# Ten warm-up products instead of thirteen, and one load for the constants, W_q and W_k

**Trace summary.** How to read it: one execution, slowest core, us unless ns; L and a number is a source line. 1 busy time by engine, 2 the same in 40 slices (tenths; PEclk the granted TensorE clock), 3 DMA queues, 4 the chain that set the end, 5 groups by cost and what they waited for, 6 DMA issues and landing times.

```text
span 50.4 us, 868 instructions; the slowest of 8 cores (47.5 to 50.4 us)
## 1 busy us (share of the span) xinstructions
PE 43.1 (85%) x310; PEld 19.9 (39%) x310; DVE 28.5 (57%) x91; ACT 34.6 (69%) x41; POOL 9.6 (19%) x21
## 2 busy tenths in 40 slices
PE   2999996958699999898999995999999999972810
PEld 2999975923206321233111311371721332412500
DVE  0069700699992199999899958100090900059860
ACT  0900416829996189999999999939998999940000
POOL 3968990000006940000000034000000000000000
PEclk9999999999955699999999999999999999999999
DMA  0575700000000000000000000000000000000032
GB/s 0 124 157 98 290 11 0 0 0 0 0 0 0 13 6 0 0 0 0 0 0 0 0 0 0 0 0 0 13 0 0 0 6 0 0 0 0 0 131 77
DMA packets 1156, 1.17 MB, mean 23 GB/s; under 512 B 256, under 2 KB 1024, under 8 KB 1152
## 3 DMA queue, kind: packets, MB, share of 16 engines
q1 hardware_dynamic: 1008, 1.11, 7.9%
q10 hardware_dynamic: 144, 0.01, 0.2%
HBM read 0.86 MB, written 0.26 MB: 22 GB/s over the span
## 4 chain that ended last, share of the span: by engine, by line
PE 58%; ACT 18%; DVE 13%; issue 7%; DVEq 0%; ACTq 0%
PE bank L446 21%; ACT probs L381 15%; PE bank L487 12%; PE bank L427 9%; PE bank L452 7%; PE bank L456 5%; PE bank L475 2%; DVE o_T L733 2%; DVE msa_T L738 2%; DVE q_pair L592 2%; DVE o_T L637 1%; ACT probs L374 1%; ACT zn_T L356 1%; DVE k_hi L600 1%; DVE y_sb L751 1%
## 5 line engine op out<-in xcount | busy, mean ns | idle before, releaser
L381 ACT ACTIVATE probs<-bank 128x1024 f32<-128x1024 f32 x28 | 26.3, 1060 | 1.9 <-PE bank L427 1.9
L446 PE MATMUL bank<-probs,v_sb 128*32 128x512 f32 (+1 forms) x160 | 17.7, 529 | 1.3 <-DVE o_T L637 0.5
L427 PE MATMUL bank<-q_st,k_st 32*128 32x512 f16 x60 | 10.0, 392 | 0.4
L427 PEld LDWEIGHTS bank<-q_st,k_st 32*128 32x128 f16 x60 | 2.6, 91 | 14.8 <-ACT probs L381 11.0
L487 PE MATMUL bank<-const-float32-0.0 128*128 128x128 f32 x26 | 5.9, 427 | 1.0 <-PEq L823 1.0
L487 PEld LDWEIGHTS bank<-const-float32-0.0 128*128 128x128 f32 x26 | 5.6, 331 | 0.9 <-issue 0.9
L446 PEld LDWEIGHTS bank<-probs,v_sb 128*32 128x32 f32 x160 | 3.5, 108 | 6.4 <-issue 3.1
L723 DVE SCALAR_TENSOR_TENSOR ffn<-gate,bank 128x512 f32<-128x512 f32 x1 | 0.7, 687 | 4.8 <-PE bank L456 4.8
L733 DVE STREAM_TRANSPOSE o_T<-bank 128x256 f32<-128x256 f32 x2 | 0.9, 450 | 4.2 <-PE bank L446 4.2
L344 POOL TENSOR_TENSOR k_act<-k_relu 128x512 f32<-128x512 f32 x1 | 1.0, 1040 | 11.6 <-DVE k_relu L718 11.6
L637 DVE STREAM_TRANSPOSE o_T<-bank 128x512 f32<-128x512 f32 x3 | 2.1, 715 | 1.8 <-PE bank L446 1.8
(11 more groups left out here) (70 smaller groups left out, 49.7 us busy)
## 6 DMA issues: line engine op xcount, KB each, us to landing
w_sb<-w_all SPq DMA_DIRECT2D x1, 320.0 KB, 3.1
z_sb<-z SPq DMA_DIRECT2D x2, 128.0 KB, 2.2
out<-y_sb SPq DMA_DIRECT2D x2, 128.0 KB, 1.7
w_sb<-w_all SPq DMA_DIRECT2D x1, 128.0 KB, 3.8
row_sb<-rows SPq DMA_DIRECT2D x1, 128.0 KB, 3.5
col_sb<-cols ACTq DMA_DIRECT2D x1, 5.5 KB, 2.3
```

The lines of the kernel that those rows point to most:

```text
L381: nc.scalar.activation(probs[:, at:at + PAIR, :], bank[:, first:first + PAIR, :], ACT.Exp, scale=EXP_SCALE, bias=-SHIFT).then_inc(s_probs, 1)
L427: mm = nc.tensor.matmul(bank[:, step_bank(m) + i, :], k_st[own, g, tile(kt)], q_st[own, g, :], start=True, stop=True)
L446: mm = nc.tensor.matmul(bank[CW * j:CW * (j + 1), at, 0:tokens.stop - tokens.start], v_sb[:, kt, GH * g + j, :], probs[:, slot(GH * u + j) ...
```

**Timings so far.**

| what | before |
|---|---|
| median of 3 runs | 52.1 us (52.08 to 52.21) |
| profiled execution | span 50.4 us on its slowest core, core 1 |
| span of the 8 cores | 47.5 to 50.4 us |
| PE busy | 43.1 us (85%) |
| ACT busy | 34.6 us (69%) |
| DVE busy | 28.5 us (57%) |
| warm-up products (L487), busy | 5.9 us |
| PE at half the granted clock, core 1 | all of 14.0 to 17.0 us, 0.50 |

**Reference program.**

```python
xn = layernorm(x)                                   # x: (8, 512, 128) f32, no weights
zn = layernorm(xn) * ln_w + ln_b
q, k, v = split(zn @ W_qkv + b_qkv)                 # 16 heads of 8
msa = softmax(q @ k.T / sqrt(8)) @ v                # 512 x 512 for each head
attn = xn + msa @ W_proj + b_proj
r = sigmoid(mix(xn, mu_r) @ W_r.T)                  # mix: token and the one before it
ffn = r * (relu(mix(xn, mu_k) @ W_k.T) ** 2 @ W_v.T)
out = x + attn + ffn
```

**Patch.** The number of warm-up products goes from 13 to 10. The 11 columns of constants, padded to 16, stand ahead of W_q and W_k in each row of one tensor, which SyncE's third DMA loads as a whole. ScalarE issues no DMA. What waited for the columns or for W_q and W_k now waits for this one load. The other five weights are a tensor of their own.

```diff
-WARM_UP = 13
+WARM_UP = 10
-C_ALL = C_LOW + 2
+C_ALL = 16
...
+        first_sb = sb("first_sb", [P, C_ALL + 2 * D])
+        col_sb = first_sb[:, 0:C_ALL]
+        w_qk = first_sb[:, C_ALL:].rearrange("p (x d) -> p x d", x=2)
+        w_sb = sb("w_sb", [P, 5, D])
-        col_sb = sb("col_sb", [P, C_ALL])
...
-            sp.dma_start(w_sb[:, 0:W_V, :], w_all[:, 0:W_V, :]).then_inc(s_w_qk, 16)
+            sp.dma_start(first_sb[:, :], w_qk_cols).then_inc(s_first, 16)
             sp.wait_ge(s_z[1], 16)
-            sp.dma_start(w_sb[:, W_V:, :], w_all[:, W_V:, :]).then_inc(s_w, 16)
+            sp.dma_start(w_sb[:, :, :], w_rest).then_inc(s_w, 16)
...
-            pool.wait_ge(s_cols, 16)
+            pool.wait_ge(s_first, 16)
...
-            pool.wait_ge(s_w_qk, 16)
...
-            act.dma_start(col_sb[:, :], cols).then_inc(s_cols, 16)
-            act.wait_ge(s_w_qk, 16)
+            act.wait_ge(s_first, 16)
             for x in range(2):
                 nc.scalar.activation(*first_weights(x), ACT.Copy, scale=GROW).then_inc(s_w_first, 1)
-            act.wait_ge(s_cols, 16)
...
-            dve.wait_ge(s_cols, 16)
+            dve.wait_ge(s_first, 16)
...
+    w_qk_cols = np.concatenate([cols, pad, by_place(w[:, 0:D]), by_place(w[:, D:2 * D])], axis=1)
```

More of the change, by code:

```diff
@@ L44 @@
 DEN_MIN, DEN_MAX = 1e-27, 1e28
-WARM_UP = 13
+WARM_UP = 10
 C_BQ, C_LNW, C_LNB, C_MU, C_LOW = 0, NG + 1, NG + 2, NG + 3, NG + 5
-C_ALL = C_LOW + 2
-W_Q, W_K, W_V, W_PROJ, W_R, W_FK, W_FV = range(7)
+C_ALL = 16
+W_Q, W_K = range(2)
+W_V, W_PROJ, W_R, W_FK, W_FV = range(5)
 AFTER_STEP = {
@@ L61, with build @@
 BUFFER_OF = (0, 4, 2)
-def build(nc, z, w_all, cols, rows, out):
+def build(nc, z, w_qk_cols, w_rest, rows, out):
     with ExitStack() as ctx:
@@ L73, in build @@
         z_sb = sb("z_sb", [P, NT, D])
-        w_sb = sb("w_sb", [P, 7, D])
+        first_sb = sb("first_sb", [P, C_ALL + 2 * D])
+        col_sb = first_sb[:, 0:C_ALL]
+        w_qk = first_sb[:, C_ALL:].rearrange("p (x d) -> p x d", x=2)
+        w_sb = sb("w_sb", [P, 5, D])
         w_v, w_proj, w_rT, w_kT, w_vT = (w_sb[:, i, :] for i in (W_V, W_PROJ, W_R, W_FK, W_FV))
-        col_sb = sb("col_sb", [P, C_ALL])
         ln_w, ln_b = (col_sb[:, i:i + 1] for i in (C_LNW, C_LNB))
@@ L152, in build @@
         s_z = [sem(f"z_half{i}_loaded") for i in range(2)]
-        s_w_qk = sem("w_q_and_w_k_loaded")
+        s_first = sem("columns_and_w_q_and_w_k_loaded")
         s_w = sem("other_weights_loaded")
-        s_cols = sem("column_constants_loaded")
         s_rows = sem("row_constants_loaded")
@@ L267, in first_weights @@
             return (w_first[:, x, :].rearrange("p (j r c) -> p j r c", j=GH, r=PARTS),
-                    w_sb[:, (W_Q, W_K)[x], :].rearrange("p (j pr c) -> p j pr c", j=GH, pr=NPG)[:, :, 0, :].unsqueeze(2)
+                    w_qk[:, (W_Q, W_K)[x], :].rearrange("p (j pr c) -> p j pr c", j=GH, pr=NPG)[:, :, 0, :].unsqueeze(2)
                     .to_broadcast([P, GH, PARTS, PAIR_G * DH]))
@@ L273, in second_weights @@
             return (w_second[:, :].rearrange("p (j x c) -> p j x c", j=GH, x=2)[:, :, x, :],
-                    w_sb[:, (W_Q, W_K)[x], :].rearrange("p (j pr c) -> p j pr c", j=GH, pr=NPG)[:, :, 1, :])
+                    w_qk[:, (W_Q, W_K)[x], :].rearrange("p (j pr c) -> p j pr c", j=GH, pr=NPG)[:, :, 1, :])
         def again_if_needed(eng):
@@ L550, in _ @@
                                 at = GH * DH * i + DH * g
-                                mm = nc.tensor.matmul(bank[CW * i:CW * i + DH, XJ + x, :], w_sb[:, w, at:at + DH], zn_T[:, :],
+                                mm = nc.tensor.matmul(bank[CW * i:CW * i + DH, XJ + x, :], w_qk[:, w, at:at + DH], zn_T[:, :],
                                                       start=True, stop=True)
@@ L809 @@
     z, w, bias = np.asarray(L0_attn_z), np.asarray(L0_attn_W_qkv), np.asarray(L0_attn_b_qkv)
-    w_all = np.stack([by_place(w[:, 0:D]), by_place(w[:, D:2 * D]), w[:, 2 * D:], by_place(np.asarray(L0_attn_W_proj).T).T,
-                      np.asarray(L0_ffn_W_r).T, np.asarray(L0_ffn_W_k).T, np.asarray(L0_ffn_W_v).T], axis=1)
+    w_rest = np.stack([w[:, 2 * D:], by_place(np.asarray(L0_attn_W_proj).T).T, np.asarray(L0_ffn_W_r).T,
+                       np.asarray(L0_ffn_W_k).T, np.asarray(L0_ffn_W_v).T], axis=1)
     b_q = bias[0:D].reshape(NPG, PAIR_G, GH, DH)
@@ L818 @@
                      np.asarray(L0_ffn_mu_k), *low], axis=1)
+    pad = np.zeros((P, C_ALL - cols.shape[1]), z.dtype)
+    w_qk_cols = np.concatenate([cols, pad, by_place(w[:, 0:D]), by_place(w[:, D:2 * D])], axis=1)
     rows = np.stack([bias[2 * D:], np.asarray(L0_attn_b_proj)])
-    shared = {"w_all": np.ascontiguousarray(w_all), "cols": np.ascontiguousarray(cols),
+    shared = {"w_qk_cols": np.ascontiguousarray(w_qk_cols), "w_rest": np.ascontiguousarray(w_rest),
               "rows": np.ascontiguousarray(rows)}
```

**Outcome.** Run time went down by 2.5%.

| what | before | after |
|---|---|---|
| median | 52.12 us (52.08 to 52.21, 5 runs) | 50.93 us (50.75 to 52.63, 5 runs) |
| ratio | | 0.975 (95%: 0.971 to 0.979) |
| profiled execution | 50.4 us span, core 1 | 48.9 us span, core 0 |
| cores in the half-clock stretch | 2 of 8 | 1 of 8 |
| issue to landing of W_q and W_k, median of 8 cores | 3.85 us | 3.4 us |

The ratio compares fast executions only, so two of the five after are left out of it: 52.63 us, whose slowest core had a mean clock of 0.933, and 50.95 us, in which three cores had a mean of 0.965.

The account below looks back on a forecast made before the run. The prediction took the slowest core to set the time, its start bound by the warm-up products on TensorE. It summed 52.1 - 1.1 (earlier start) + 0.1 (later clock rise), load 0, to 51.1 us, range 50.3 to 52.4.

Parts of the forecast that it names:

- The step on the start: Late cores: three fewer warm-up products free TensorE 1.36 us earlier; normalised tiles then bound q and k starts; gain 1.1 us.
- The step that missed: Merged load: constants come a little later, ScalarE is spared one issue, nothing on either chain waits for them; worth 0.
- The steps on the clock: TensorE's clock: some cores may rise later, 0.1 us; the 1.5 us half-clock stretch still strikes one core of eight, earlier.
- a later rise: After the shorter burst and a pause before the q products, some cores may reach full clock later; cost 0.1 us.
- The strongest way to the other side: Late cores miss their rise, run q, k, v at half clock, still meet the stretch: 52.7 us; slower by over 0.3%: 0.24.
- The sum: Whole kernel: 52.1 - 1.1 for the start + 0.1 for the later rise = 51.1 us.

**Why the prediction was right, and where a step missed.**

The forecast was 51.1 us in a range of 50.3 to 52.4; the kernel took 50.93 us against 52.12, ratio 0.975 (0.971 to 0.979).

**The main cause** is that TensorE is free for real work earlier on the cores whose clock rises late. Thirteen warm-up products held it until 6.86 us on such cores; ten hold it until 5.6 us. The first q product of the slowest core moved from 8.04 to 6.53 us, its span from 50.4 to 48.9 us: the same 1.5 us. Both cores ran their warm-up at the low level to its end or nearly so (5.90 us for thirteen products, 4.57 us for ten), and both met the half-clock stretch, about 3 us among the scores at 1.2 GHz that makes a core 1.5 to 1.6 us longer. With ten products alone the kernel took 51.5 us, with the merged load alone 51.99, with both 50.93 and, run again, 51.09, against 52.15. So the shorter warm-up is the larger part, and the merged load adds to it.

**The step on the start** (three products fewer free TensorE by 1.36 us, then the normalised tiles bound it and the q products start at 6.7 to 7.0 us, worth 1.1 us) held in its size, and its mechanism on part of the cores. TensorE was free 1.27 us earlier, and q products started at 6.46 to 6.94 us on all eight cores. The tiles bound five of them; on the three whose warm-up stayed at the low level to its end, the ten products and the turns behind them were still on the chain, with starts of 6.75, 6.92 and 6.93 us. That the tiles are the floor below this was shown with seven products: TensorE then waited 0.9 to 1.4 us for a tile on every core, and the q products started no earlier, at 6.56 to 7.10 us.

**The step that missed** is the one on the load: "nothing on either chain waits for them, so it is worth 0". With thirteen products it was almost so: the load alone brought 0.16 us. Once the warm-up is short, W_q and W_k are next in line. With ten products and the loads apart they landed 3.5 to 4.7 us after their issue, and ScalarE's scaling of them was on the chain to the first q product on ten cores of sixteen in two traces, where TensorE stood idle 0.2 to 0.5 us in the first of the two; with ten products and the merged load that was one core of sixteen. The kernel took 0.4 to 0.6 us more with ten products alone than with both parts. Not all of that is the wait for the weights: in the trace with ten products alone, a core that waited for z instead ended only 0.1 us before the slowest (49.7 against 49.8 us). I read slack from a chain that the change itself was about to shorten: on core 1 before, ScalarE's scaling began at 5.43 us and the products were needed at 8.04, but with the start moved to 6.6 us that slack is gone.

**What in the load does it** is less settled. With W_q and W_k contiguous but the columns still on ScalarE's queue they landed as late as before (median 3.95 us, against 3.85 before, 4.05 with ten products alone and 3.4 in two traces of the changed kernel), and the kernel took 51.37 us. So their place in memory does not explain it; what remains is the further DMA of 144 small packets at the same moment. The Trainium skill, page "DMA: Bandwidth & Descriptors", section on queues, rings and completion order, states that each DMA engine takes turns between the queues that have work for it, a packet at a time. The landings agree with that; no run here shows the turns themselves, nor whether the same DMA on SyncE's queue would have cost as much. The merged load landed after medians of 3.7 to 3.75 us in three other traces, so the difference is a few tenths and one trace doesn't carry it.

**The steps on the clock.** I had forecast that the half-clock stretch, worth 1.5 us, would still strike one core of eight, only earlier: it struck core 0 between 12 and 16 us, where before it lay between 13 and 18. I had set 0.1 us for a later rise: with ten products two of the eight cores (4 and 6) ran their turns at the low level (1.29 us for four instructions) and had risen early in the q products (1.19 us for four, against 1.11). That is about the size that I had set, but neither core was the slowest, so in this trace it cost the time nothing. The strongest way to the other side, in which late cores run their q and k products at half clock, did not come in the first trace of the changed kernel. With seven products it came on seven cores, where the six q and k instructions took up to 2.90 us instead of 1.53. When the changed kernel was run again one core of eight took 2.90 us as well, though its clock had risen during the warm-up, and with 49.3 us it was the slowest of the eight.

**The sum survived the miss** because the 1.1 us was taken with the tiles as the floor, and that is where the merged load lets it be. With the load left as it was, ten products brought 0.65 us (51.5 us), not the 1.0 us net of the sum. With both, the kernel gained 1.19 us, and 1.08 when run again; so the number lies close although the load had no price in it, and in that there is luck.

**What stays open** is what decides which core meets the stretch. In five traces with ten or thirteen products it struck only cores whose warm-up had stayed at the low level for all or nearly all of its length, but not all of those. With sixteen products it struck none in four executions, though the q products of the slowest core began 2.1 us later than with ten, and the kernel took 51.11 us, about as much as with ten. The Trainium skill, page "TensorE: Matmul & The Clock Gate", Part 1, states that the gate's watch runs freely and is not set to the kernel's start, so that the point of the rise varies. The traces agree: on the eight cores of before, the same 13 products took 5.90 us on core 1, 5.37 on core 4 and 5.17 on core 7, whose clocks rose earlier. How the pauses among the first scores stand to that watch was not tried.

**What to carry to other kernels.**

Before calling a load free because nothing waits for it, shorten the chain on paper by the forecast gain and look who is next: here ten products alone brought 0.65 us, the load alone 0.16 and both together 1.1 to 1.2. Where several cores start at chance phases of the clock, take the span of the slowest as start of the first real product plus a fixed length with or without the half-clock stretch; this explains every core of five traces, but not the cores that ran their first products at half clock. A warm-up has two prices, the time it holds TensorE and the pause that follows it, and more of it may cost no more than less: 7, 10 and 16 products lay within 0.2 us of each other, each for another reason: with 7 the first products ran at half clock, with 10 one core met the later stretch, with 16 the start was late.

**What the runs showed of the hardware.**

- The same kernel from the first q product on takes 40.7 to 40.9 us or 42.4 us, and nothing between, on all 40 cores of five traces (before, after, ten products alone, the merged load alone, sixteen products); the nine cores with 42.4 us are those whose granted clock is 0.50 for about 3 us between 12 and 18 us.
- The granted clock is shown as 1.00 in the first microseconds also where the warm-up products took a median of 421 ns each, the same as throughout the thirteen products on core 1 before, which never rose, against 272 to 274 ns for the quickest in bursts that did rise. The low level before the first rise is read from the durations, not from that column.
- A DMA of 5.5 KB on another queue went with a later landing of the 128 KB beside it: medians of 3.85 to 4.05 us in three traces, against 3.4 to 3.75 us for the merged 136 KB in five. Single cores overlap (3.0 to 4.7 us against 2.9 to 4.7).
